# Low-bit one-hots of an adjacency build: one comparison per block with a per-partition scalar, written contiguously

**Profile.** One profiled execution on the slowest core, in us unless ns is written; L12 is line 12 of the kernel. 1 busy time (PEld: TensorE's weight loads), 2 busy tenths in 40 slices (PEclk: granted clock), 3 DMA queues, 4 the chain that ended last, 5 costly groups with the idle time before them and its releaser, 6 DMA issues. The chain is left out here.

```text
span 2799.2 us, 42813 instructions
## 1 busy us (share of the span) xinstructions
PE 2176.8 (78%) x11250; PEld 1659.9 (59%) x11251; DVE 1318.7 (47%) x3383; ACT 1071.6 (38%) x1924; POOL 321.5 (11%) x373
## 2 busy tenths in 40 slices
PE   0168999999999999789999999481008999999500
PEld 0146888788788887468888888371004666666300
DVE  4778666666666665632222222377002333333467
ACT  0155666666666665532222222371111222222111
POOL 2401000000000000000000000152760000000265
PEclk9999999999999999899999999655558999999855
DMA  1125311111111111322222222550621111111255
GB/s 56 32 67 188 122 53 54 51 48 50 53 53 53 53 53 65 92 96 90 80 80 80 80 82 69 204 181 17 216 88 49 57 59 57 60 56 60 91 155 154
DMA packets 138141, 231.39 MB, mean 83 GB/s; under 512 B 20285, under 2 KB 108704, under 8 KB 138092
## 3 DMA queue, kind: packets, MB, share of 16 engines
q1 hardware_dynamic: 116380, 170.96, 18.2%
q0 software_dynamic: 17456, 50.68, 5.8%
q10 hardware_dynamic: 4256, 9.21, 0.9%
HBM read 122.18 MB, written 108.60 MB: 82 GB/s over the span
## 5 line engine op out<-in xcount | busy, mean ns | idle before, releaser
L738 PE MATMUL sum_ps_b<-h,counts 128*128 128x512 f32 x2401 | 655.2, 409 | 0.0
L1227 PE MATMUL sum_ps_p<-h,wide 128*128 128x512 f32 x2401 | 558.4, 392 | 8.9 <-DVE wide L1161 8.9
L1227 PEld LDWEIGHTS sum_ps_p<-h,wide 128*128 128x128 f32 x2401 | 448.4, 188 | 100.8 <-DVE wide L1161 9.3
L738 PEld LDWEIGHTS sum_ps_b<-h,counts 128*128 128x128 f32 x2401 | 430.8, 192 | 72.3
L761 ACT ACTIVATE counts<-group_ps 128x784 fp32r<-128x784 f32 x392 | 324.0, 827 | 306.9 <-PE group_ps L729 305.1
L729 PE MATMUL group_ps<-key_onehot,lo_onehot 128*128 128x98 bf16 x3136 | 351.4, 269 | 5.0 <-DVE lo_onehot L691 5.0
L729 PEld LDWEIGHTS group_ps<-key_onehot,lo_onehot 128*128 128x128 bf16 x3136 | 263.3, 118 | 100.2 <-issue 77.5
L691 DVE TENSOR_TENSOR lo_onehot<-iota,loT 128x1024 bf16<-128x1024 f16 x392 | 268.6, 685 | 0.0
L1751 PE MATMUL ye_ps<-ew,hidT 128*128 x912 | 227.3, 392 | 0.0
L691 DVE TENSOR_TENSOR key_onehot<-iota,keyT 128x784 bf16<-128x784 f16 x392 | 219.1, 559 | 4.4 <-PE group_ps L729 3.3
L1741 PE MATMUL hid_ps<-ew,xeT 128*128 x456 | 216.6, 598 | 0.4 <-issue 0.2
(11 more groups left out here) (215 smaller groups left out, 2218.5 us busy)
## 6 DMA issues: line engine op xcount, KB each, us to landing
counts<-count_bytes SPq DMA_DIRECT2D x49, 784.0 KB, 3.3
bytes_in<-counts SPq DMA_DIRECT2D x49, 784.0 KB, 4.4
expert_rows<-zero_row POOLq DMA_DIRECT2D x6, 2432.0 KB, 28.0
xe<-expert_rows SPq DMA_DIRECT2D x114, 128.0 KB, 2.1
expert_out<-ye SPq DMA_DIRECT2D x114, 128.0 KB, 1.7
ew<-in_L_ffn_w ACTq DMA_DIRECT2D x2, 4096.0 KB, 27.9
ew<-in_L_ffn_w SPq DMA_DIRECT2D x4, 2048.0 KB
z_t<-zt_b SPq DMA_DIRECT2D x49, 128.0 KB, 1.7
```

The source lines that it names most:

```text
L738: last = pe.matmul(s.sum_ps[1 - r][:], counts[1 - r][:, h, :], m.h[:, h, :, :].rearrange("p a d -> p (a d)"), start=(h == 0), stop=(h == N ...
L1227: last = pe.matmul(s.sum_ps[r][:], counts[r][:, h, :], m.h[:, h, :, :].rearrange("p a d -> p (a d)"), start=(h == 0), stop=(h == NT - 1))
```

**Timings so far.**

| | us |
|---|---|
| time, median of 3 | 2741.73 (2739.5 to 2744.66) |
| the profiled execution's span | 2799.2 |
| build stage, first one-hot matmul to last wide matmul | 246 to 1117 of the span |
| 600 to 800 us: TensorE busy | 200.0 |
| 600 to 800 us: TensorE weight loads busy | 160.35 |
| 600 to 800 us: VectorE busy | 122.21 |
| 600 to 800 us: ScalarE busy | 128.40 |
| granted TensorE clock in 600 to 800 us | 1.00 |
| strided one-hot weight load L729, mean | 0.118 (x3136) |
| low one-hot tile L691, 1024 elements, mean | 0.685 (x392) |
| key one-hot tile L691, 784 elements, mean | 0.559 (x392) |
| byte conversion of 768 elements: VectorE / ScalarE, mean | 0.553 / 0.835 |

**Reference program.**

```python
def _gcn_conv(z, W, b, row, col, n):          # n = 6250, 206250 edges with the loops
    norm = _gcn_norm(row, col, n)             # dis[row] * dis[col]
    h = z @ W
    msg = h[row] * norm[:, None]
    return jax.ops.segment_sum(msg, col, num_segments=n) + b
...
x = x + _L0_gnn_ref(_layernorm(x, axis=-1), edge_index, ...)     # two of these convolutions
x = x + _L0_ffn_ref(_layernorm(x, axis=-1)[None], ...)[0]
```

**Patch.** The low one-hots are laid out block after block, so that a block's 128 weights are contiguous. They are made by eight comparisons of 128 elements per group (64 a tile), each against a scalar per partition, in place of one broadcast comparison of 1024 elements; `loT` is therefore kept in f32. The steps of the stage are written out instead of looping over 44 of the tiles. One of VectorE's three byte conversions a tile (q = 4) goes to ScalarE.

```diff
-    BY_VECTOR = (2, 4, 6)
+    BY_VECTOR = (2, 6)
...
-        lo1 = [ctx.enter_context(nc.sbuf_tensor(f"lo_onehot{i}", [P, 2, P, 4], BF16)) for i in range(AHEAD)]
+        lo1 = [ctx.enter_context(nc.sbuf_tensor(f"lo_onehot{i}", [P, 8, P], BF16)) for i in range(AHEAD)]
...
-            for t in range(4):
-                body(t, t % 2, t // 2, True, t >= 1, t >= 2)
-            with engine.Fori(0, (NT - 4) // 2) as i:
-                for k in range(2):
-                    body(i * 2 + (4 + k), k, i + 2, True, True, True)
-            body(NT - 1, (NT - 1) % 2, (NT - 1) // 2, True, True, True)
-            body(NT, NT % 2, NT // 2, False, True, True)
-            body(NT + 1, (NT + 1) % 2, (NT + 1) // 2, False, False, True)
+            for t in range(NT + 2):
+                body(t, t % 2, t // 2, t < NT, 1 <= t <= NT, t >= 2)
...
+        def lo_onehots(dve, out, first):
+
+            for v in range(8):
+                last = dve.tensor_scalar(out[:, v, :], m.iota16[:], m.loT[:, first + v:first + v + 1], None, ALU.is_equal)
+            last.then_inc(s_one, 1)
...
-                                one_hots(dve, key1[q % AHEAD], KEYS, m.keyT[:, blocks])
-                                one_hots(dve, lo1[q % AHEAD], P, m.loT[:, blocks])
+                                first = t * UNITS + q * 8
+                                key_onehots(dve, key1[q % AHEAD], m.keyT[:, first:first + 8])
+                                lo_onehots(dve, lo1[q % AHEAD], first)
...
-                                        last = pe.matmul(group_ps[q % RING][:, 4 * g + c, 0:KEYS], lo1[q % AHEAD][:, g, :, c],
+                                        last = pe.matmul(group_ps[q % RING][:, 4 * g + c, 0:KEYS], lo1[q % AHEAD][:, 4 * g + c, :],
                                                          key1[q % AHEAD][:, g, :, c], start=True, stop=True)
...
-        with nc.sbuf_tensor("keyT", [P, NBLK], FP16) as m.keyT, nc.sbuf_tensor("loT", [P, NBLK], FP16) as m.loT:
+        with nc.sbuf_tensor("keyT", [P, NBLK], FP16) as m.keyT, nc.sbuf_tensor("loT", [P, NBLK], F32) as m.loT:
```

More of the change, by code:

```diff
@@ L673, in steps, with key_onehots @@
         def steps(engine, body):
-            for t in range(4):
-                body(t, t % 2, t // 2, True, t >= 1, t >= 2)
-            with engine.Fori(0, (NT - 4) // 2) as i:
-                for k in range(2):
-                    body(i * 2 + (4 + k), k, i + 2, True, True, True)
-            body(NT - 1, (NT - 1) % 2, (NT - 1) // 2, True, True, True)
-            body(NT, NT % 2, NT // 2, False, True, True)
-            body(NT + 1, (NT + 1) % 2, (NT + 1) // 2, False, False, True)
+            for t in range(NT + 2):
+                body(t, t % 2, t // 2, t < NT, 1 <= t <= NT, t >= 2)
         def eighth(q):
             return q * 6, (q + 1) * 6 if q < GROUPS - 1 else NT
-        def one_hots(dve, out, width, column):
-            dve.tensor_tensor(out[:], m.iota4[:, 0:width, :].unsqueeze(1).to_broadcast([P, 2, width, 4]),
-                              column.rearrange("p (g c) -> p g c", g=2).unsqueeze(2).to_broadcast([P, 2, width, 4]),
+        def key_onehots(dve, out, column):
+            dve.tensor_tensor(out[:], m.iota4[:, 0:KEYS, :].unsqueeze(1).to_broadcast([P, 2, KEYS, 4]),
+                              column.rearrange("p (g c) -> p g c", g=2).unsqueeze(2).to_broadcast([P, 2, KEYS, 4]),
                               ALU.is_equal).then_inc(s_one, 1)
+        def lo_onehots(dve, out, first):
+            for v in range(8):
+                last = dve.tensor_scalar(out[:, v, :], m.iota16[:], m.loT[:, first + v:first + v + 1], None, ALU.is_equal)
+            last.then_inc(s_one, 1)
         with nc.Block() as block:
@@ L702, in step @@
                                 wait(dve, s_group, t * GROUPS + (q - AHEAD + 1))
-                                blocks = slice(t * UNITS + q * 8, t * UNITS + q * 8 + 8) if isinstance(t, int) else bass.ds(t * UNITS + q * 8, 8)
-                                one_hots(dve, key1[q % AHEAD], KEYS, m.keyT[:, blocks])
-                                one_hots(dve, lo1[q % AHEAD], P, m.loT[:, blocks])
+                                first = t * UNITS + q * 8
+                                key_onehots(dve, key1[q % AHEAD], m.keyT[:, first:first + 8])
+                                lo_onehots(dve, lo1[q % AHEAD], first)
                             if prod and q in BY_VECTOR:
@@ L714, in step @@
                             if tail and q == 5:
-                                tail_stats(dve, t - 2, r, m, s, LAST if isinstance(t, int) and t - 2 == NT - 1 else P)
+                                tail_stats(dve, t - 2, r, m, s, LAST if t - 2 == NT - 1 else P)
                     steps(dve, step)
```

**After the run.** New time over old: 1.0208, so slower.

| | before | after |
|---|---|---|
| time, median, us | 2742.75 (2739.5 to 2744.66, 4 runs) | 2799.2 (2798.88 to 2800.48, 4 runs) |
| ratio to before, 95% interval | | 1.0208 (1.0194 to 1.0223) |
| build stage, first one-hot matmul to last wide matmul, us | 246.0 to 1117.6: 871.6 | 230.7 to 1155.6: 924.9 |
| distance of the tail's statistics from tile to tile, us | 17.70 | 18.73 |

The kernel is slower by 56.5 us. (The profiled execution of before was 57 us longer than its median through differences in other stages, so whole spans of the two profiles are not compared here, only stretches of the build stage and the start of it.)

What follows compares the result with a forecast made beforehand. VectorE was to become the build stage's pacer at about 16.9 us a tile, against 17.6 us before: 49 x -0.7 = -34 us, plus 6 us for the first tile, gives -28 us, 2714 us, range 2665 to 2785.

Steps and rivals of the forecast that it cites:

- the wait of 0.6 us a tile: Build stage: 0.6 us a tile added to VectorE's work because the tail's statistics wait for ScalarE's extra conversion.
- the 26 ns a load: Build-stage one-hot matmuls: contiguous weight loads last 92 ns, not 118; if throughput, 64 loads save 1.7 us a tile.
- TensorE sets the pace and VectorE is ahead of it: Build stage before the change: TensorE always busy, 17.3 us a node tile; VectorE, busy 61%, is ahead.
- one comparison costs 0.16 us: Low one-hots on VectorE: 0.13 us fixed plus 0.03 us at four elements a cycle; eight cost 1.3 us.
- VectorE needs 16.3 us of work a tile: Build stage: 8 x (0.48 + 1.3), two byte conversions 1.0 and tail 0.9 make VectorE's 16.3 us a tile.
- ScalarE stays clear at 12 us a tile: Build stage: with one more byte conversion ScalarE rises to about 12 us a tile and does not limit.
- the first tile costs 6 us: First tile of the build stage: no product hides VectorE's longer work there, adding 6 us.
- at 0.2 us for each comparison VectorE needs 18.5 us a tile and the kernel takes 2795 us: Build-stage slower case: comparisons at two elements a cycle or with larger fixed part; about 2795 us.
- the time stays within a few us of before if only the load gain fails: Build-stage case: contiguous loads save nothing, all else holds; time within a few us of before.

**Why the prediction was wrong.**

The prediction was 2714 us, 28 us less; measured were 2799.2 us, 56.5 us more. Two of its steps failed: the wait of 0.6 us a tile that it gave VectorE (the path behind that wait cost 54 us), and the 26 ns a load that contiguous weights were to save (they save 1.8 ns).

**The main cause.** VectorE does its instructions one after another, and each tile it stops at the tail's statistics of q = 5 until ScalarE's relu is done; the one-hots of group 6, which TensorE needs next but one, stand behind it. The change lengthened this path at both ends: ScalarE makes one more byte conversion of 0.84 us just ahead of the relu, and the low one-hots behind the statistics take 1.30 us instead of 0.60. From the matmuls of group 4 to those of group 6 it became 5.33 us, where it was 4.30 us and TensorE's own pace. A tile takes 18.73 us instead of 17.70: 47 steps have both a build and a tail, 47 x 1.03 = 48.4 us, and the first tile, built with no product beside it at 1.78 us a group instead of 1.08, adds 8 x 0.70 = 5.6 us. Together 54 us, where the stage grew by 53.3. With the statistics moved two groups later and all else as changed, the kernel took 2745.0 us, 54.2 us less.

**At the start of the stage.** TensorE's wait before the first one-hot matmul is 8.16 us instead of 3.59. The first two sets of eight comparisons, beside GpSimd's issue of six transfers, lasted 5.26 and 4.84 us, where eight last 1.38 us later on. Both lengths came back within 0.01 us in the two other kernels with the short comparisons, and the wait was 3.58 or 3.59 us in the kernels with the broadcast comparison, the written-out steps and the moved conversion included. With these 4.6 us the sum is 57.9 us (53.3 + 4.6) against 56.5 measured. That GpSimd's issue is what holds the comparisons up is argued from their standing side by side; no run moved the one away from the other.

**The shares.** With the moved conversion (and the written-out steps) alone the kernel took 14.7 us more; with the written-out steps alone it took the same time within the interval; with the comparisons and the written-out steps but the conversion left on VectorE it took 21.4 us more (2762.9 against 2741.5). The two sum to 36 us and not to 56, because the kernel before had some slack on this path, which is used up only once, and both of these runs had the written-out steps, which add slack (0.11 us a tile). That is 0.40 us a tile, 19 us; with it the sum is 55 us. In the timelines, from group 4 to group 6: the relu starts 0.73 us later behind the copy of the counts (1.45 instead of 0.72 us), the comparisons are 0.70 us longer; against this the low one-hots of before lay ready for 0.35 us and now for 0.06 us (0.29 us of slack gone), and the statistics start 0.11 us sooner behind the relu, as with the written-out steps alone. 0.73 + 0.70 - 0.29 - 0.11 = 1.03 us a tile, as measured. With the conversion alone the same sum is 0.33 us (measured 18.04 - 17.70 = 0.34), with the comparisons alone 0.30 us (measured 18.00 - 17.70 = 0.30).

**Step by step.**

- *That TensorE sets the pace and VectorE is ahead of it*: right for the sums of work, and for the kernel before. But VectorE waited 4.60 us a tile before the statistics and had only 0.35 us to spare behind them. I read its 61% busy time as room; the room was in front of the wait.
- *That contiguous loads save 26 ns each, if that is throughput*: this step failed, and with it the whole gain. With contiguous reading alone the kernel before took 5.8 us less, 1.8 ns a matmul instead of 26. The 92 ns were of loads on 48 partitions in the expert stage, and the length of a load that runs beside matmuls isn't what it costs (7 ns shorter, 1.8 ns saved). The Trainium skill, "TensorE: Matmul & The Clock Gate", section "Weight-path perf modes — Fast Weight Load (FWL) and DoubleRow", gives the read pattern of the fast load as "4 chunks of 32 columns, packed or strided". By that no large gain was to be had here from contiguity, and the 5.8 us agree.
- *That one comparison costs 0.16 us, 0.13 us fixed and 0.03 us for its 128 elements*: the sum was right. Eight last 1.38 us with 0.24 us for the last, so one starts every 0.16 us; how that divides, no run shows. The Trainium skill, "VectorE: DVE Perf Modes", section "The perf-mode tier table (the rule you actually need)", gives `tensor_scalar` on bf16 in SBUF the 4x rate; an estimate from that and the page's clock of 0.96 GHz is 33 ns for 128 elements. The measured 0.16 us agrees with it if the fixed part is the 0.13 us of the forecast.
- *That VectorE needs 16.3 us of work a tile and 0.6 us for the wait*: the work is about right (170.4 us in 200 us at 18.73 us a tile is 16.0 us; the terms listed for it add up to 16.1 us, not 16.3), the wait is not, and this step failed. It is 2.70 us a tile. I had seen the conversion ahead of the relu, and sized the wait by a guess instead of following one path from group 4 to group 6 in the timeline. That ScalarE stays clear at 12 us a tile held for its busy time (12.2 us), not for this path.
- *That the first tile costs 6 us*: right, 5.6 us. The 4.6 us at the start of the stage were not in the sum.
- *That at 0.2 us for each comparison VectorE needs 18.5 us a tile and the kernel takes 2795 us*: the time came out there by luck. A comparison costs 0.16 us, and the 18.5 us leave out the wait of 0.6 us that the forecast itself counts; with it this case comes to about 2820 us. VectorE's throughput wasn't the limit: with the statistics moved it was busy 183.1 of 200 us and TensorE all of them.
- *That the time stays within a few us of before if only the load gain fails*: here the wait failed too, so the measured 56.5 us don't speak against it. With the statistics moved later, which takes the path behind the wait away, the kernel took 2745.0 us, 3.5 us more than before, which bears it out.

**What to carry to other kernels.**

On an engine that works in order, spare time ahead of a wait is not spare time behind it: before you give such an engine, or the engine it waits for, more work, take the slack of each wait's successor from the timeline (when its output was ready, and when it was used), here 0.35 us, where a busy share of 61% lets one believe in 6.9 us a tile. When a short instruction with a late input stands ahead of work that is due, put it behind that work; here that was worth 54 us for moving one call. And the length of an overlapped instruction in the profile is not its price: take the distance between starts.

**What the runs showed of the hardware.**

- Reading 128 bf16 weights with a step of four elements instead of contiguously cost 1.8 ns a matmul of 98 columns (2741.49 against 2735.69 us over 3136 of them), though the load's mean was 118 against 111 ns.
- A VectorE comparison of 128 fp16 elements with an f32 scalar per partition, written as bf16, starts every 0.16 us in a row. The broadcast comparison before it took 0.60 us for 1024 elements. By the lengths of 1024 and 784 elements, 685 and 559 ns, an element of it takes 0.52 ns, so an estimate is 0.54 us for the elements and 0.06 us fixed. Eight short comparisons take 1.30 us for the same 1024 elements.
- Beside GpSimd's issue of six transfers (8.2 us) one such comparison lasted up to 3.12 us instead of 0.24 us, and the first eight 5.26 us instead of 1.38 us; the broadcast comparison beside the same issue kept its 0.69 us. That the issue is the cause is not shown.
